# Scores two units ahead of values, and a GpSimd select for the first layer's causal mask in the second attention pass

## Chip, cores and metric

One core of a Trainium2 chip runs the whole program in one launch. The metric is device time in microseconds (us), the median of several runs; lower is better.

## What is computed

Two pre-norm transformer layers over x of 1 x 2048 x 256 (f32), each an attention of 16 heads of 16 and a mixture of experts, each added to x. Both attentions are causal; only the second has a position bias:

```python
scores = jnp.einsum('bhtd,bhsd->bhts', q, k) * scale          # layer 0
causal = jnp.triu(jnp.full((Tn, Tn), neg, dtype=scores.dtype), k=1)
probs = jax.nn.softmax(scores + causal, axis=-1)
y = jnp.einsum('bhts,bhsd->bhtd', probs, v)
...
scores = jnp.where(causal[None, None], -jnp.inf, scores)      # layer 1
scores = scores + _alibi_bias(S)[None]
```

Outputs are f32. The feed-forward halves (a merged-expert mixture in layer 0, a top-2 mixture with a shared expert in layer 1) are not touched.

## The kernel before

x stays in SBUF. A layer projects queries, keys and values in four blocks of 512 tokens, cuts queries and keys into three bfloat16 parts that go through DRAM into the stacked tiles `q_stack` and `k_stack`, runs attention, then the output product and the mixture.

Attention works on four groups of four heads, in two passes.

- **Pass A** finds each query's largest score. A step (`step_mm`, L830) is a score product of 128 queries by 512 keys or less into one of three PSUM banks; VectorE takes the maximum of it (`step_max`, L1099). Where the tile touches the diagonal, a second product of a triangle of large negative numbers with the identity (L834) masks it. After the steps of a block of 512 queries comes a row step: the maxima are transposed (L811), copied (L1110) and cut into three parts by GpSimd (`split_max`, L588 to L596), which sends them by three DMAs (L600) into rows of `q_stack`, so that pass B's product subtracts the maximum. There are 140 maximum steps and four row steps in a group.
- **Pass B** goes by units: a block b of 512 queries and a tile j of 128 keys, four heads. `scores` makes transposed scores in two halves of two heads (L846) in PSUM banks 0 to 3; ScalarE takes the exponential of each half (L700) into one of four half-slots of `probs`; `values` (L862) multiplies the four heads' probabilities with `v_all`, summing over the block's tiles in one PSUM bank. At the last tile VectorE reads the sums out, divides and transposes (`output`, L1116 to L1127), and GpSimd stores the block (`store_y`, L607). A group has 40 units, a layer 160. The last four tiles of a block touch the diagonal; their widths are 512, 384, 256 and 128. In these 64 units a layer, `scores` adds for each head a mask product of 128 columns (L850).

Before pass B starts, pass A's first 24 steps run beside the projections. Both passes then interleave: steps of one group of pass A beside units of the group before. One list, `SCHEDULE`, is made when the program is built, by a planner that advances modelled clocks of TensorE, VectorE and ScalarE: it places a pass A step when that is ready, else the next segment of pass B. Segments stand as scores of unit k+1, then values of unit k. TensorE runs this list in order. VectorE and GpSimd run `SIDE_ORDER`, the steps and the outputs of it, in order too: a GpSimd instruction that waits holds back all that is behind it. SyncE's queue follows the same list for its loads. In the last units of a layer no pass A step is left, and output products (L881) stand between the units.

`work`, 8192 f32 a partition, holds the four half-slots in columns 0 to 4095; columns 5120 to 8191 hold `qk_p`, the parts on their way to DRAM. After the row step of the first group's last block GpSimd also adds a bias to x, one instruction for each block (`add_row`, L565).

Of the kernel before, what the change touches and what calls it, by code (L numbers as in the profile page):

```python
# [123 lines left out]
NBLK = NG * NB  # L124
ROWS_NS = 8500
# [3 lines left out]
def schedule():  # L129
# [15 lines left out]
    segments = [("scores", 0, 0), ("scores", 0, 1)]  # L145
    for k in range(NG * NU):
        segments += [("scores", k + 1, 0), ("scores", k + 1, 1)] if k + 1 < NG * NU else []
        segments.append(("values", k))
# [50 lines left out]
def side_order():  # L199


    order, waiting = [], None
    for event in SCHEDULE:
        if event[0] == "values":
            if waiting is not None:
                order.append(waiting)
                waiting = None
            k = event[1]
            b, j, _ = UNITS[k % NU]
            if j == TPB * (b + 1) - 1:  # L210
                waiting = ("output", k // NU * NB + b)
        elif event[0] == "step":
            order.append(event)
            if waiting is not None:
                order.append(waiting)
                waiting = None
    order.append(waiting)
    return order
# [34 lines left out]
def two_layers(nc, x, attn_w0, attn_w1, columns, rows, gate_up0, down0, merge0, dominant0,  # L253
               w1, w2, b2, sw1, sw2, place_q, place_k, ones, expert_of_row, out):
    with ExitStack() as ctx:
# [19 lines left out]
        probs = work[:, 0:4096].rearrange("p (s k c) -> p s k c", s=4, k=2)  # L275
# [95 lines left out]
        at_exp = sems("at_exp", 2)  # L371
        at_pv = sems("at_pv", 2)
# [41 lines left out]
        def _(sp):  # L414
# [78 lines left out]
            for l in range(2):  # L493
# [15 lines left out]
                for what, n in SIDE_ORDER:  # L509
# [6 lines left out]
                    elif A_STEPS[n % NA][0] == "row":  # L516
                        blk = n // NA * NB + A_STEPS[n % NA][1]
                        if blk < NB - 1:
                            sp.wait_ge(a_row[l][blk % 2], 48 * (blk // 2 + 1))
                            for b in ((0, 1), (2,), (3,))[blk]:  # L520
                                load_parts(1, b, b + 1, at_stack[l][1])
                        elif blk == NB + 1:
                            sp.wait_ge(a_split[l], blk + 1)
                            if l == 1:
                                sp.wait_ge(down_mm[0], NT // 2)
                            load_mix(l)
# [15 lines left out]
        def _(pool):  # L542
# [65 lines left out]

            for l in range(2):
# [19 lines left out]
                for what, n in SIDE_ORDER:  # L629
                    if what == "output":  # L630
                        if n == NBLK - 1:
                            ln_root_of(2 * l + 1, 0)
                        store_y(l, n)
                    elif A_STEPS[n % NA][0] == "row" and n >= EARLY:
                        split_max(l, n)
                        if n // NA == 0 and A_STEPS[n][1] == NB - 1:
                            for b in range(NB):
                                add_row(l, 2 * l + 1, b, ln_xn[2 * l], TPB * (b + 1))
# [8 lines left out]
        def _(act):  # L647
# [34 lines left out]
            for l in range(2):  # L682
# [11 lines left out]
                for k in range(NG * NU):  # L694
                    w = UNITS[k % NU][2]
                    for hh in range(2):
                        act.wait_ge(at_score[l], 2 * k + hh + 1)
                        if hh == 0 and k >= 2:
                            act.wait_ge(at_pv[l], k - 1)
                        act.activation(probs[:, (2 * k + hh) % 4, :, 0:w], psum[:, 2 * hh:2 * hh + 2, 0:w], ACT.Exp).then_inc(at_exp[l], 1)  # L700
# [49 lines left out]
        def _(pe):  # L750
# [86 lines left out]
            def scores(l, k, hh):  # L837
# [6 lines left out]
                for h in (2 * hh, 2 * hh + 1):  # L844
                    diag = j >= TPB * b
# [7 lines left out]
            def values(l, k):  # L853
# [6 lines left out]
                pe.wait_ge(at_exp[l], 2 * k + 2)  # L860
                for h in range(G):
                    last = pe.matmul(psum[32 * h:32 * h + HD + 1, O_BANK, TB - w:TB], v_all[:, j, G * grp + h, :],  # L862
                                     probs[:, (2 * k + h // 2) % 4, h % 2, 0:w], start=(j == 0), stop=(j == TPB * (b + 1) - 1),
# [164 lines left out]
        def _(dve):  # L1028
# [249 lines left out]
            for l in range(2):  # L1278
# [11 lines left out]
                for what, n in SIDE_ORDER:  # L1290
                    if what == "step":
                        if n >= EARLY:
                            step_max(l, n)
                        continue
                    if n == NBLK - 1:
# [119 lines left out]
```

## Time and profile before

| | us |
|---|---|
| median of three runs | 1402.87 |
| lowest and highest | 1398.38, 1407.25 |
| the profiled execution, its own time | 1405.89 |
| its span, first to last instruction | 1404.1 |
| busy in the span: TensorE, VectorE, ScalarE, GpSimd | 1338.7, 1019.4, 664.0, 218.8 |

Layer 0's pass B runs from 75.7 us (first L846) to about 537 us, layer 1's from 762 to about 1217 us. TensorE's records overlap, since a matmul's end is modelled: what one costs is the distance from start to start, or its piece of the chain that ended last, which cuts overlaps out. An "idle" with a releaser says which instruction of which engine ended the wait. A wait that stands at a weight load (PEld) is no idle time of the array while an earlier matmul still streams.

### The profile page before, as it was taken

The numbers are of one execution on the slowest core, as the hardware profiler recorded it, in microseconds if no ns is written. First come the engines' busy times: TensorE is split into PE (matmuls) and PEld (weight loads), VectorE is DVE, ScalarE is ACT, GpSimd is POOL, SyncE is SP. The second block draws the span as 40 slices with busy tenths as digits, with TensorE's granted clock in tenths as the row PEclk, the third lists the DMA queues.
The fourth block names the chain that finished last, engine by engine and source line by source line (L and its number), as shares of the span: only waits on it lengthen the run. The fifth ranks groups of instructions, "written<-read, shape, count | busy, mean of one in ns | idle before, by whom it ended". The sixth has DMA issues, their size and how long they took to land.

```text
span 1404.1 us, 20003 instructions
## 1 busy us (share of the span) xinstructions
PE 1338.7 (95%) x7768; PEld 602.9 (43%) x7768; DVE 1019.4 (73%) x2093; ACT 664.0 (47%) x826; POOL 218.8 (16%) x362
## 2 busy tenths in 40 slices
PE   6899999999999999999999999999999999999998
PEld 4433334333333344656465333433333333465565
DVE  5699889898889624445358998998898892386655
ACT  3334465666666663121324355566566667522121
POOL 3411411211111100000123105102102201100000
PEclk9989899999999999999999999999999999999999
DMA  6551026005000000100226210450060000100000
GB/s 180 147 129 27 1 51 121 5 5 91 13 5 9 5 4 5 42 1 1 68 76 146 66 28 5 99 92 6 15 101 6 1 12 5 35 1 15 15 16 16
DMA packets 39705, 58.53 MB, mean 42 GB/s; under 512 B 11848, under 2 KB 30536, under 8 KB 39368
## 3 DMA queue, kind: packets, MB, share of 16 engines
q1 hardware_dynamic: 35002, 52.66, 16.5%
q0 software_dynamic: 4608, 4.60, 1.3%
q8 instruction: 61, 1.00, 0.3%
q14 instruction: 34, 0.28, 0.1%
HBM read 37.96 MB, written 14.68 MB: 37 GB/s over the span
## 4 chain that ended last, share of the span: by engine, by line
PE 84%; DVE 12%; issue 1%; ACT 1%; POOL 1%; DMA 1%; DVEq 0%; POOLq 0%
PE psum L862 19%; PE psum L830 17%; PE psum L846 16%; PE psum L950 9%; PE psum L930 6%; DVE mx L1099 6%; PE psum L938 3%; PE psum L788 3%; PE psum L881 2%; PE psum L850 2%; PE psum L796 2%; PE psum L834 2%; DVE area L1116 1%; PE psum L894 1%; DVE work L1248 1%
## 5 line engine op out<-in xcount | busy, mean ns | idle before, releaser
L1099 DVE TENSOR_REDUCE mx<-psum 128x1 f32<-128x512 f32 (+3 forms) x1120 | 680.0, 667 | 58.0 <-PE psum L830 32.7
L700 ACT ACTIVATE work<-psum 128x1024 f32<-128x1024 f32 (+3 forms) x640 | 541.8, 893 | 379.2 <-PE psum L846 239.1
L830 PE MATMUL psum<-k_stack,q_stack 108*128 108x512 bf16 (+7 forms) x1280 | 389.8, 360 | 14.7 <-DVE mx L1099 13.4
L846 PE MATMUL psum<-q_stack,k_stack 99*128 99x512 bf16 (+7 forms) x1280 | 347.9, 353 | 1.7 <-ACT work L700 1.3
L862 PE MATMUL psum<-work,v_all 128*17 128x512 f32 (+3 forms) x2560 | 297.4, 537 | 6.8 <-DVE area L1116 6.1
L830 PEld LDWEIGHTS psum<-k_stack,q_stack 96*128 96x128 bf16 (+1 forms) x1280 | 115.3, 99 | 296.8 <-DVE mx L1099 235.9
L846 PEld LDWEIGHTS psum<-q_stack,k_stack 99*128 99x128 bf16 (+1 forms) x1280 | 118.4, 99 | 147.1 <-ACT work L700 60.3
L950 PE MATMUL psum<-w_mix,work 128*128 128x256 f32 x512 | 122.2, 403 | 1.8 <-DVE work L1248 1.8
L950 PEld LDWEIGHTS psum<-w_mix,work 128*128 128x128 f32 x512 | 103.4, 203 | 18.2 <-DVE work L1248 2.4
L834 PE MATMUL psum<-tri,ident_bf 128*128 128x128 bf16 x512 | 102.0, 225 | 0.0
L850 PE MATMUL psum<-ident_bf,tri 128*128 128x128 bf16 x512 | 99.1, 219 | 0.0
L1138 DVE TENSOR_TENSOR xs<-psum,xs 128x512 f32<-128x512 f32 x32 | 22.1, 691 | 94.6 <-PE psum L881 47.5
L930 PE MATMUL psum<-xT,w_mix 128*128 128x512 f32 x192 | 87.9, 603 | 1.2 <-DVE work L1239 1.2
L862 PEld LDWEIGHTS psum<-work,v_all 128*17 128x17 f32 x2560 | 42.5, 95 | 100.6 <-issue 57.8
L588 POOL TENSOR_TENSOR area<-area,zeros 16x128 bf16<-16x128 f32 x32 | 14.2, 444 | 438.3 <-DVE area L1110 438.3
L938 PE MATMUL psum<-xT,w_mix 128*128 128x512 f32 x160 | 79.6, 625 | 0.0
L1248 DVE TENSOR_TENSOR work<-psum,work 128x512 f32<-128x512 f32 x56 | 38.6, 690 | 49.6 <-PE psum L917 49.3
L570 POOL TENSOR_TENSOR rstd<-lnt,neg_half 128x4 f32<-128x4 f32 x16 | 16.3, 1017 | 305.0 <-DVE lnt L1045 305.0
L788 PE MATMUL psum<-xT,w_attn 128*128 128x512 f32 x128 | 62.9, 629 | 0.7 <-ACT xT L651 0.7
L721 ACT ACTIVATE work<-psum,cols 128x512 f32<-128x512 f32 x32 | 22.0, 687 | 85.6 <-DVE work L1248 44.5
L1222 DVE SCALAR_TENSOR_TENSOR xs<-q_stack,rt,xs 128x256 f32<-128x256 f32 x128 | 60.9, 519 | 1.0
L607 POOL DMA_DIRECT2D xT<-area x32 | 18.1, 566 | 275.5 <-DVE area L1127 275.5
(109 smaller groups left out, 926.8 us busy)
## 6 DMA issues: line engine op xcount, KB each, us to landing
q_parts<-work SPq DMA_DIRECT2D x32, 192.0 KB, 2.7
k_parts<-work SPq DMA_DIRECT2D x32, 192.0 KB, 3.1
xT<-area POOLq DMA_DIRECT2D x32, 128.0 KB, 2.5
q_stack<-q_parts SPq DMA_DIRECT2D x16, 192.0 KB, 3.2
k_stack<-k_parts SPq DMA_DIRECT2D x16, 192.0 KB, 3.7
q_stack<-q_parts SPq DMA_DIRECT2D x4, 768.0 KB, 9.4
k_stack<-k_parts SPq DMA_DIRECT2D x4, 768.0 KB, 18.2
xs<-x SPq DMA_DIRECT2D x4, 512.0 KB, 7.7
```

Of the source, the lines that this page charges most:

```text
L700: act.activation(probs[:, (2 * k + hh) % 4, :, 0:w], psum[:, 2 * hh:2 * hh + 2, 0:w], ACT.Exp).then_inc(at_exp[l], 1)
L788: last = pe.matmul(psum[:, bank, :], w_attn[:, which, k, m * P:(m + 1) * P], xT[:, k, b * TB:(b + 1) * TB], start=(k == 0), stop=(k == KD ...
L830: last = pe.matmul(dst, q_stack[0:KA[l], par, i // TPB, h0 + h, i % TPB * P:(i % TPB + 1) * P], k_stack[0:KA[l], par, s0 // TB, h0 + h, s0 ...
L834: last = pe.matmul(dst[:, w - P:w], ident_bf[:, :], tri[:, :], start=False, stop=True)
L846: last = pe.matmul(psum[:, h, 0:w], k_stack[0:KB[l], grp % 2, j // TPB, h, j % TPB * P:(j % TPB + 1) * P], q_stack[0:KB[l], grp % 2, b, h, ...
L850: last = pe.matmul(psum[:, h, 0:P], tri[:, :], ident_bf[:, :], start=False, stop=True)
L862: last = pe.matmul(psum[32 * h:32 * h + HD + 1, O_BANK, TB - w:TB], v_all[:, j, G * grp + h, :], probs[:, (2 * k + h // 2) % 4, h % 2, 0:w ...
L930: last = pe.matmul(psum[:, HID_BANKS[2 * (n % 2) + s], :], w[:, k, m * P:(m + 1) * P], xb(k), start=(k == 0), stop=(k == KD - 1))
L938: last = pe.matmul(psum[:, HID_BANKS[n % 4], :], w, xb(k), start=(k == 0), stop=(k == KD - 1))
L950: last = pe.matmul(dst, hidden[:, m, c0:c0 + P], w[:, m, :], start=(m == 0), stop=(m == mm - 1))
L1099: V.tensor_reduce(mx[:, h0:h0 + nh, i, s0 // TB], slot[:, 0:nh * w].rearrange("p (h c) -> p h c", h=nh), AX.X, ALU.max).then_inc(a_max[l], 1)
L1222: V.scalar_tensor_tensor(row, b2_rows[:, e, :], rt[:, 5, q, e:e + 1], row, ALU.mult, ALU.add).then_inc(b2_add, 1)
```

## The change

`LEAD = 2`: the segments stand as scores of unit k+2, then values of unit k. `probs` has eight half-slots and takes all of `work`, so it lies over `qk_p`: ScalarE waits before unit 2 until all parts are stored, and otherwise for the values of four units before instead of two. In layer 0, `scores` makes no mask product. For each diagonal unit GpSimd gets an entry `select` in its order, at the place of the unit's second score half: for each half it waits for the exponential and sets to zero, in place, the first 128 columns' probabilities whose key lies behind the query (`affine_select`, 128 partitions by two heads of 128 columns). `values` of such a unit waits for both. Layer 1 keeps its mask products and has no selects. The bias additions are put one behind each row step of the second group.

```diff
 
 NSTEP = NG * NA
 NBLK = NG * NB
+LEAD = 2
+SLOTS = 8
 ROWS_NS = 8500
 OUT_NS = 2000
 
...
             return step_end[n - 1] + 400
         return step_end[n - 3] if n >= 3 else 0.0
 
-    segments = [("scores", 0, 0), ("scores", 0, 1)]
+    segments = [("scores", k, hh) for k in range(LEAD) for hh in range(2)]
     for k in range(NG * NU):
-        segments += [("scores", k + 1, 0), ("scores", k + 1, 1)] if k + 1 < NG * NU else []
+        segments += [("scores", k + LEAD, 0), ("scores", k + LEAD, 1)] if k + LEAD < NG * NU else []
         segments.append(("values", k))
     for seg in segments:
         k = seg[1]
...
             b, j, _ = UNITS[k % NU]
             if j == TPB * (b + 1) - 1:
                 waiting = ("output", k // NU * NB + b)
+        elif event[0] == "scores" and event[2] == 1 and UNITS[event[1] % NU][1] >= TPB * UNITS[event[1] % NU][0]:
+            order.append(("select", event[1]))
         elif event[0] == "step":
             order.append(event)
             if waiting is not None:
...
         k_stack = sb("k_stack", [P, 2, NB, G, TB], BF16)
         v_all = sb("v_all", [P, NT, H, HD + 1])
         work = sb("work", [P, 8192])
-        probs = work[:, 0:4096].rearrange("p (s k c) -> p s k c", s=4, k=2)
+        probs = work[:, :].rearrange("p (s k c) -> p s k c", s=SLOTS, k=2)
         qk_p = work[:, 5120:8192].bitcast(BF16).rearrange("p (s r c) -> p s r c", s=4, r=3)
         hidden = work[:, 0:MMAX * TB].rearrange("p (m c) -> p m c", m=MMAX)
         act_outs = [work[:, at:at + 2 * TB].rearrange("p (s c) -> p s c", s=2) for at in (3072, 5120)]
...
         at_place = sems("at_place", 2)
         at_score = sems("at_score", 2)
         at_exp = sems("at_exp", 2)
+        at_select = sem("at_select")
         at_pv = sems("at_pv", 2)
         at_ofree = sems("at_ofree", 2)
         at_dve = sems("at_dve", 2)
...
                             load_stack(l, n // NB + 2)
                         elif l == 0 and n == NBLK - 1:
                             sp.wait_ge(at_yn[l], NBLK)
-                    elif A_STEPS[n % NA][0] == "row":
+                    elif what == "step" and A_STEPS[n % NA][0] == "row":
                         blk = n // NA * NB + A_STEPS[n % NA][1]
                         if blk < NB - 1:
                             sp.wait_ge(a_row[l][blk % 2], 48 * (blk // 2 + 1))
...
                 r0 = 64 * (grp % 2)
                 pool.wait_ge(at_yn[l], blk + 1)
                 pool.dma_start(yT[r0:r0 + 64, grp // 2, b * TB:(b + 1) * TB], y_n[0:P:2, b % 2, :]).then_inc(at_y[l][b % 2], 16)
+
+            def select(k):
+
+                for hh in range(2):
+                    pool.wait_ge(at_exp[0], 2 * k + hh + 1)
+                    p = probs[:, (2 * k + hh) % SLOTS, :, 0:P]
+                    pool.affine_select(out=p, in_=p, compare_op=ALU.is_ge, fill=0.0, base=0,
+                                       pattern=[[0, 2], [1, P]], channel_multiplier=-1).then_inc(at_select, 1)
 
             for l in range(2):
                 if l == 0:
...
                         if n == NBLK - 1:
                             ln_root_of(2 * l + 1, 0)
                         store_y(l, n)
+                    elif what == "select":
+                        if l == 0:
+                            select(n)
                     elif A_STEPS[n % NA][0] == "row" and n >= EARLY:
                         split_max(l, n)
-                        if n // NA == 0 and A_STEPS[n][1] == NB - 1:
-                            for b in range(NB):
-                                add_row(l, 2 * l + 1, b, ln_xn[2 * l], TPB * (b + 1))
+                        if n // NA == 1:
+                            b = A_STEPS[n % NA][1]
+                            add_row(l, 2 * l + 1, b, ln_xn[2 * l], TPB * (b + 1))
                 if l == 1:
                     for b in range(NB):
                         if b:
...
 
                 for k in range(NG * NU):
                     w = UNITS[k % NU][2]
+                    if k == SLOTS // 4:
+                        for n in range(4):
+                            act.wait_ge(pj_out[l][n], 32 * NB)
                     for hh in range(2):
                         act.wait_ge(at_score[l], 2 * k + hh + 1)
-                        if hh == 0 and k >= 2:
-                            act.wait_ge(at_pv[l], k - 1)
-                        act.activation(probs[:, (2 * k + hh) % 4, :, 0:w], psum[:, 2 * hh:2 * hh + 2, 0:w], ACT.Exp).then_inc(at_exp[l], 1)
+                        if hh == 0 and k >= SLOTS // 2:
+                            act.wait_ge(at_pv[l], k - SLOTS // 2 + 1)
+                        act.activation(probs[:, (2 * k + hh) % SLOTS, :, 0:w], psum[:, 2 * hh:2 * hh + 2, 0:w], ACT.Exp).then_inc(at_exp[l], 1)
 
                 def hidden_rows(b):
                     if l == 0:
...
                 if k:
                     pe.wait_ge(at_exp[l], 2 * (k - 1) + hh + 1)
                 for h in (2 * hh, 2 * hh + 1):
-                    diag = j >= TPB * b
+                    diag = l == 1 and j >= TPB * b
                     last = pe.matmul(psum[:, h, 0:w], k_stack[0:KB[l], grp % 2, j // TPB, h, j % TPB * P:(j % TPB + 1) * P],
                                      q_stack[0:KB[l], grp % 2, b, h, TB - w:TB],
                                      start=True, stop=not diag)
...
                     if blk:
                         pe.wait_ge(at_ofree[l], blk)
                 pe.wait_ge(at_exp[l], 2 * k + 2)
+                if l == 0 and j >= TPB * b:
+                    pe.wait_ge(at_select, 2 * (TPB * blk + j - TPB * b + 1))
                 for h in range(G):
                     last = pe.matmul(psum[32 * h:32 * h + HD + 1, O_BANK, TB - w:TB], v_all[:, j, G * grp + h, :],
-                                     probs[:, (2 * k + h // 2) % 4, h % 2, 0:w], start=(j == 0), stop=(j == TPB * (b + 1) - 1),
+                                     probs[:, (2 * k + h // 2) % SLOTS, h % 2, 0:w], start=(j == 0), stop=(j == TPB * (b + 1) - 1),
                                      skip_group_check=True)
                 last.then_inc(at_pv[l], 1)
 
...
                         if n >= EARLY:
                             step_max(l, n)
                         continue
+                    if what == "select":
+                        continue
                     if n == NBLK - 1:
 
                         for pair in range(EARLY_OUTS):
```

## Rows read from the trace of the kernel before

**Rows 1.** The page, chain that ended last: shares by engine, then by line.

```profile
PE 84%; DVE 12%; issue 1%; ACT 1%; POOL 1%; DMA 1%; DVEq 0%; POOLq 0%
PE psum L862 19%; PE psum L830 17%; PE psum L846 16%; PE psum L950 9%; PE psum L930 6%; DVE mx L1099 6%; PE psum L938 3%; PE psum L788 3%; PE psum L881 2%; PE psum L850 2%; PE psum L796 2%; PE psum L834 2%; DVE area L1116 1%; PE psum L894 1%; DVE work L1248 1%
```

**Rows 2.** Windows: stretch, length, busy time of PE, PEld, DVE, ACT, POOL; clock, DMA.

```profile
270.00:280.00 10.00, 10.00 (x92) 4.72 (x90) 8.10 (x15) 5.37 (x8) 4.28 (x11) 1.00 0.02 3
310.00:320.00 10.00, 10.00 (x63) 3.26 (x62) 9.52 (x17) 5.81 (x6) 0.00 (x0) 1.00 0.01 2
```

**Rows 3.** Chain in order of time, 262 to 286 us: start, length, what.

```profile
270.45 0.22 PE psum L846
270.67 0.06 PE psum L850
...
272.39 0.98 PE psum L862 x8
...
275.62 0.21 PE psum L811
...
277.16 0.77 PE psum L862 x8
...
279.40 0.56 PE psum L862 x8
...
281.92 0.34 PE psum L862 x8
...
283.18 0.69 DVE mx L1099
```

**Rows 4.** Timeline of VectorE, same stretch; in brackets idle before, and releaser.

```profile
273.79 0.69 DVE L1099 TENSOR_REDUCE mx<-psum 128x1 f32<-128x512 f32 x1 [0.35 <-PE psum L834]
...
278.29 4.62 DVE L1099 TENSOR_REDUCE mx<-psum 128x1 f32<-128x512 f32 x7 [0.32 <-PE psum L830]
```

**Rows 5.** Groups by line and shape, 200 to 480 us: busy, mean ns, idle.

```profile
L1099 DVE TENSOR_REDUCE mx<-psum 128x1 f32<-128x512 f32 x299 | 187.4, 683 | 13.8 <-PE psum L830 10.9 <-PE psum L834 2.0
L850 PE MATMUL psum<-ident_bf,tri 128*128 128x128 bf16 x176 | 34.1, 219 | 0.0
```

**Rows 6.** Waits, 200 to 480 us: total us, times, longest.

```profile
PEld psum L862 <- issue: 18.1, 63, 0.4
PEld psum L862 <- ACT work L700: 5.7, 19, 0.4
```

**Rows 7.** Groups by line, GpSimd, whole span.

```profile
L547 POOL TENSOR_SCALAR_AFFINE_SELECT ident<-ident 128x128 f32<-128x128 f32 x1 | 0.3, 292 | 0.2 <-POOL zeros L545 0.2
L565 POOL TENSOR_TENSOR xs<-xs,brow 128x1024 f32<-128x1024 f32 x12 | 27.9, 2346 | 11.6 <-DVE xn L1065 7.7 <-DVE area L1065 3.8
```

**Rows 8.** Timeline: one row step, its cut on GpSimd and its three DMA issues.

```profile
483.11 0.28 PE L811 MATMUL psum<-ident,nmax 128*16 128x128 f32 x1
...
483.80 0.45 POOL L588 TENSOR_TENSOR area<-area,zeros 16x128 bf16<-16x128 f32 x1 [13.28 <-DVE area L1110]
...
486.57 1.48 POOL L600 DMA_DIRECT2D q_stack<-area  x3 [0.29 <-POOL area L596]
```

**Rows 9.** Timeline: row step of the second group's third block, values of unit 41.

```profile
220.28 0.27 PE L811 MATMUL psum<-ident,nmax 128*16 128x128 f32 x1
...
223.52 0.84 PE L862 MATMUL psum<-work,v_all 128*17 128x384 f32 x8
```

**Rows 10.** Chain in order of time behind that row step, 214 to 234 us.

```profile
223.00 6.16 DVE mx L1099 x10
229.16 0.63 DVE area L1116
...
229.84 1.05 PE psum L862 x8
```

**Rows 11.** Windows (as rows 2) in a stretch that VectorE paces, first group.

```profile
120.00:122.00 2.00, 1.37 (x4) 0.30 (x4) 2.00 (x4) 0.00 (x0) 1.50 (x3) 1.00 0.04 8
...
124.00:126.00 2.00, 2.00 (x10) 0.67 (x8) 2.00 (x5) 0.00 (x0) 0.00 (x0) 0.50 0.86 203
```

## The prediction, made before the changed kernel ran

> **What bounds the kernel.** I read the chain that ended last first, because it says which engine's work ends late: TensorE has 84% of it, VectorE 12%, GpSimd and DMA 1% each [rows 1]. The mask products that the change touches (L850) are 2% of it. TensorE's share of busy time would not say this, since its records overlap; so next I read the chain in order of time in a stretch of diagonal units [rows 3]. There it runs over TensorE alone from 262 us to 283 us, and each mask product is a piece of 0.06 us between score pieces of 0.22 us. The reader is to see that in such a stretch nothing but TensorE's order decides.
>
> The windows say where that holds. With diagonal units in it, a stretch of 10 us has VectorE busy 8.10 us; with whole units and many pass A steps it has 9.52 [rows 2]. VectorE's own timeline confirms the first: between runs of maxima it idles 0.35 and 0.32 us, each time released by a product of TensorE [rows 4]. So TensorE is the bound where the masks are, and VectorE is close behind: from 200 to 480 us the large maxima alone keep it busy for 187.4 us and wait 13.8 us [rows 5]. In the first group it is the bound outright: at 120 us TensorE is busy 1.37 of 2 us and VectorE all of it, and two windows later the granted clock is 0.50, the 1.2 GHz level [rows 11].
>
> **The change, part by part.**
>
> *Mask products.* Layer 0 has 64 diagonal units of four heads: 256 products go. One costs 0.06 us on the chain [rows 3] (its record of 219 ns [rows 5] overlaps the next); 270.73 less 270.45 less 0.22 says the same, and I use 0.057: 14.6 us, 0.91 us for a block's four units. That is the upper bound of the gain; the lower one is nothing, where VectorE paces. 13 of the 16 blocks lie in stretches like rows 3 or behind the last pass A step: 11.9 us. VectorE has to follow, and its idle pieces of 0.35, 0.32 and others allow most of 0.91 us a block; I take 85%, 10.1 us. The three other blocks are the first group's, paced by VectorE: I take 30% of 2.7 us, 0.8 us. Together 10.9 us.
>
> The Trainium skill has another price: "TensorE: Matmul & The Clock Gate", section on the back-to-back issue gap, gives about 81 ns for a matmul of 128 columns in a stream of weight loads and matmuls. By it the 256 products would be 20.7 us (an estimate from that page). The row has 0.06 us and is this kernel's, so it decides.
>
> *Scores two units ahead.* Scores of unit k+1 already wait for the exponential of unit k, since they use the same PSUM banks, and stand in front of values k. So values never wait longest on ScalarE: their weight loads wait 5.7 us on it in 280 us, at most 0.4 us, as long as those that wait for nothing visible [rows 6]. PSUM still holds one unit, so scores do not run freer. I price the gain at nothing; the cover is the score halves that stand in between. A small loss is likely: where a block's sum must be read out (L1116) before the next block's values, what stands between them on TensorE at a group's start is scores of width 256 instead of 384, 4 x 0.055 = 0.22 us less cover. Three such places in each of two layers are 1.3 us, and with the first units I take 1.5 us (0 to 3). ScalarE's wait for the stored parts falls into the first group's wait for its rows and costs nothing; without that cover it would be under 1 us, once a layer.
>
> *Selects.* 128 instructions of 2 x 128 columns. The one row of this operation is 292 ns for 128 columns [rows 7]; so the bounds are 0.29 us (columns free) and 0.58 us (twice). I take 0.51, near the upper end, as the columns are twice as many and in two pieces: 1.02 us a unit, 65 us on an engine that is busy 219 of 1404 us. Most are hidden: values k stand behind scores k+2, which wait for the exponential of unit k+1, at least 0.7 us after that of unit k.
>
> They are not hidden behind a row step. GpSimd's order is strict, and in `SIDE_ORDER` with a lead of two a select stands right behind a row step at five places (before units 41, 62, 80, 102 and 120). A row step takes GpSimd from 0.69 us after its TensorE piece for 4.25 us, three DMA issues among it [rows 8]: it is free at 4.94 us, the select is done at 5.96. I walk TensorE's order to the values that need it.
>
> - Units 80 and 120: row 0.21, nine steps at 0.22, scores of half of 512, of 384 and of 256 (0.44, 0.66, 0.44), values 0.56 and 0.34: 4.6 us. Wait 1.4 us; since VectorE's maxima slow that walk, I take 1.0 each (0 to 1.5).
> - Units 62 and 102: eleven steps and more values, over 6 us. No wait.
> - Unit 41: the row step now carries one moved bias addition (2.31 to 2.35 us, [rows 7]), so the select is done at 8.3 us. The walk is 0.21, six steps, 0.33 + 0.44 + 0.22 of scores, values 0.34 and 0.98: 3.8 us; in the trace, with values 41 one place earlier, it is 3.24 us [rows 9]. Wait 4.5 us. Part of it is lost time anyway: behind this row step the chain goes over ten maxima for 6.16 us and the sum's read-out, for which TensorE waits until 229.84 [rows 10]. I take 3.0 on the path (1.5 to 4.5).
>
> That makes 5.0 us (1.5 to 7.5). What is late next behind values 41 is the products of pass A, then the maxima. Moving the bias additions removes 7 us of GpSimd work behind the first group's last row step; what stood behind it there is not due until the next group: nothing gained.
>
> *Sum.* -10.9 + 1.5 + 5.0 = -4.4 us. Against the profiled execution, 1405.89 us, that is 1401.5; that execution lies 3.0 us above the median of the runs shown, so from 1402.87 I forecast 1398.5 us.
>
> **Rivals.**
>
> 1. *All masks on the path.* TensorE alone decides, the waits fall into slack: 1402.87 - 14.6 = 1388.3 us. For it: rows 3 show each mask in the chain. Against: VectorE's 12% of the chain, and the first group.
> 2. *VectorE takes it.* What TensorE saves it spends waiting for a free bank of pass A, and the selects' waits fall into the same slack: gain 3, loss 3 to 5, about 1404 us. For it: 9.52 of 10 us busy in the stretches between [rows 2]. Against: idle 0.35 and 0.32 just where masks are [rows 4].
> 3. *GpSimd's queue holds TensorE (slower).* If values came within 1 us of the row step at all five places, each would wait about 5 us, plus 2.35 at unit 41: 27 us of loss, and 1402.87 - 10.9 + 1.5 + 27 = 1420.5 us. It decides from an average wait of 1.9 us at the five places (9.4 us, what is left of the gain). For it: the order is strict and 4.25 us long [rows 8], and a long wait can bring the 1.2 GHz clock, as at 124 us [rows 11]. Against: at four of five places the walk is 4.6 us or more.
> 4. *Masks dearer than their piece.* By the gap between a score product's start and the next, were a weight load exposed in it, 0.08 us instead of 0.057: 20.5 us, 75% of it gained, 15.4 - 6.5: 1394 us. Against: rows 3 have 0.06 throughout. The page named above is the only support.
>
> That the change does nothing is excluded: 256 instructions go from the order that sets the end.
>
> **How the numbers follow.** Forecast 0.46 (1393 to 1402.5), rival 1 0.16, rival 2 0.20, rival 3 0.14, rival 4 0.04. The likeliest gives 1398.5 us. The range goes down to rival 1 with some 2 us of the runs' own spread (1398.4 to 1407.3), 1386, and up past rival 2 and a good half of the way to rival 3, where the bounds of waits and selects end with little of the masks gained: 1412. That leaves out less than 2 in 10. One per cent, 14 us, is about what a measurement of this kernel can tell from no change. Faster by more needs under 1388.8: half of rival 1 and a little of rival 4, 0.11. Slower by more, over 1416.9: most of rival 3, 0.10. Within: 0.79.
>
> **What would show it.** L850 with 256 records; the select with a mean of 0.42 to 0.58 us; weight loads of L862 waiting for GpSimd some 5 to 7 us in total, the longest, near 4 us, at unit 41; VectorE busier than 8.10 of 10 us in diagonal stretches and with a larger share of the chain; layer 1's attention as long as before within 2 us. I am wrong if a select takes 1 us or more, if waits for selects come at most diagonal units and not at row steps alone, or if layer 1, which loses no instruction, moves by more than 5 us.

## The result, and the profile after

The changed kernel takes 1408.32 us (median of 20 runs, 1402.26 to 1410.47), the kernel before beside it 1405.35 us (20 runs, 1398.28 to 1410.96). The ratio is 1.0035 [1.0021, 1.0049]: slower by 4.9 us [3.0, 6.9], where 4.4 us less were forecast. On another chip the unchanged comparison gave 1.0070 [1.0048, 1.0091]. Executions of one kernel differ in their mean granted clock (0.969 to 0.976 in the later runs of before; 0.966 to 0.968 in 18 of the 20 after, 0.975 in two), so before has four traces and after three; each experiment has one.

What was to go went, and the chain leans more on VectorE than in [rows 1]. The page's chain that ended last, shares by engine and by line:

```profile
PE 79%; DVE 15%; issue 2%; POOL 2%; ACT 2%; DMA 0%; DVEq 0%; POOLq 0%
PE psum L883 18%; PE psum L849 16%; PE psum L865 14%; DVE mx L1120 9%; PE psum L971 8%; PE psum L951 6%; PE psum L959 3%; PE psum L807 3%; PE psum L902 2%; PE psum L815 2%; PE psum L853 2%; ACT work L719 1%; PE psum L915 1%; PE psum L783 1%; DVE work L1269 1%
```

Lines moved: L865 are the scores (L846 before), L883 the values, L849 and L853 pass A, L619 the select, L1120 the maxima, L1137 the read-out of a block's sum. Groups by line, whole span (busy us, mean ns | idle before):

```profile
L619 POOL TENSOR_SCALAR_AFFINE_SELECT work<-work 128x256 f32<-128x256 f32 x128 | 50.6, 410 | 157.5 <-ACT work L719 156.5
L869 PE MATMUL psum<-ident_bf,tri 128*128 128x128 bf16 x256 | 49.6, 219 | 0.0
```

A select is 0.41 us, between the bounds of 0.29 and 0.58, and the mask products are layer 1's 256. Windows that answer [rows 2], moved with the stretches, which come some 6 us later here; the diagonal one first:

```profile
276.00:286.00 10.00, 10.00 (x79) 3.92 (x77) 8.67 (x17) 5.46 (x9) 8.99 (x18) 1.00 0.01 2
316.00:326.00 10.00, 10.00 (x66) 3.29 (x63) 9.58 (x17) 5.51 (x7) 1.63 (x4) 1.00 0.00 0
```

VectorE went from 8.10 to 8.67 of 10 us in the diagonal stretch: it followed. The waits (us in total, times, longest) show where the loss sits:

```profile
PE psum L883 <- POOL work L619: 5.1, 3, 3.4
DVE lnt L1071 <- POOL rstd L575: 19.8, 10, 9.6
```

The first row is the wait that the prediction priced: three times, 3.37 us at unit 41 and 0.85 us each at units 80 and 120. The second is not in the prediction: VectorE's wait for a root (1 over a square root, for a layer norm) of GpSimd. In the trace of before that row is:

```profile
DVE lnt L1050 <- POOL rstd L570: 11.4, 10, 1.2
```

**The stages.** I cut the span at the starts of the read-outs, from VectorE's timeline (L1116 before, L1137 after; 16 a layer, numbered from 0). "Between" runs from layer 0's last read-out to layer 1's first; then come layer 1's read-outs and the end.

| us | start to 2 | 2 to 4 | 4 to 14 | 14 to 15 | between | layer 1 | end | span |
|---|---|---|---|---|---|---|---|---|
| before, mean of 4 traces | 175.25 | 54.42 | 264.63 | 41.15 | 248.61 | 431.39 | 186.89 | 1402.35 |
| its lowest, highest | 173.66, 176.91 | 53.39, 55.49 | 264.61, 264.65 | 41.15, 41.15 | 247.53, 250.91 | 431.32, 431.47 | 186.84, 186.94 | 1399.5, 1404.1 |
| after, first trace | 178.68 | 59.41 | 256.06 | 41.59 | 251.23 | 430.69 | 183.54 | 1401.2 |
| after, second | 176.69 | 57.82 | 255.99 | 41.58 | 255.24 | 431.11 | 186.87 | 1405.3 |
| after, third | 179.74 | 57.85 | 256.02 | 41.58 | 255.14 | 431.17 | 186.90 | 1408.4 |

From read-out 4 to 14, before repeats to 0.04 us and after gains 8.6 us; the prediction's terms make 5.8 us there (ten blocks at 0.78 us of masks, less 2.0 us of waits). It is given back in two places: +3.4 to +5.0 us from 2 to 4, and +0.4 us from 14 to 15 with +2.6 to +6.6 us between the attentions. Read-out 2 also comes 1.4 to 4.5 us later. Layer 1 moved by under 1 us.

**Place one, unit 41.** Timeline of after around the second group's third row step:

```profile
220.02 0.27 PE L830 MATMUL psum<-ident,nmax 128*16 128x128 f32 x1
...
223.71 1.05 PE L883 MATMUL psum<-work,v_all 128*17 128x512 f32 x8 [0.83 <-DVE area L1137]
223.76 1.48 POOL L605 DMA_DIRECT2D q_stack<-area  x3 [0.30 <-POOL area L601]
...
225.26 2.35 POOL L570 TENSOR_TENSOR xs<-xs,brow 128x1024 f32<-128x1024 f32 x1
...
227.56 0.76 POOL L619 TENSOR_SCALAR_AFFINE_SELECT work<-work 128x256 f32<-128x256 f32 x2
...
228.46 0.88 PE L883 MATMUL psum<-work,v_all 128*17 128x384 f32 x8 [3.37 <-POOL work L619]
...
229.93 0.69 DVE L1120 TENSOR_REDUCE mx<-psum 128x1 f32<-128x512 f32 x1 [3.60 <-PE psum L849]
```

The select stands behind three DMA issues and the moved bias addition (2.35 us). TensorE waits 3.37 us, and with it VectorE, 3.60 us. Windows of the same stretch (columns as [rows 2]; the third figure from the end is the granted clock):

```profile
226.00:228.00 2.00, 0.00 (x0) 0.00 (x0) 0.32 (x1) 0.00 (x0) 2.00 (x3) 1.00 1.00 184
228.00:230.00 2.00, 1.54 (x10) 0.45 (x11) 0.07 (x1) 0.00 (x0) 1.99 (x6) 0.78 1.04 137
230.00:232.00 2.00, 2.00 (x6) 0.60 (x4) 1.31 (x2) 1.02 (x1) 0.33 (x1) 0.50 0.97 129
...
234.00:236.00 2.00, 2.00 (x6) 0.70 (x5) 1.40 (x3) 1.02 (x1) 0.00 (x0) 0.51 1.11 158
236.00:238.00 2.00, 2.00 (x23) 1.09 (x22) 1.76 (x3) 1.11 (x2) 0.00 (x0) 1.00 1.04 135
```

While TensorE idles the clock is still granted in full; then it runs at 0.50, the 1.2 GHz level, until 236 us. Summed over 2 us windows as length x 2 x (1 - clock), that is 6.8 us at half clock, which costs half of it again. In the second and third trace of after it is 3.4 us, behind the same wait of 3.37 us. Read-out 3 to 4 takes 8.29 us in all four traces of before, 15.14 us in the first of after, 13.55 and 13.58 us in the others; 8.29 + 3.37 + 6.8/2 = 15.1 and 8.29 + 3.37 + 3.4/2 = 13.4 account for them.

**Place two, the end of layer 0.** Timeline of after; L575 is the root for the next norm, which stands in GpSimd's order at layer 0's last output:

```profile
523.86 0.17 DVE L1066 TENSOR_SCALAR lnt<-mv 128x4 f32<-128x4 f32 x1
...
527.23 0.40 POOL L619 TENSOR_SCALAR_AFFINE_SELECT work<-work 128x256 f32<-128x256 f32 x1 [30.00 <-ACT work L719]
...
531.39 1.77 PE L883 MATMUL psum<-work,v_all 128*17 128x384 f32 x24
531.84 0.77 POOL L619 TENSOR_SCALAR_AFFINE_SELECT work<-work 128x256 f32<-128x256 f32 x2 [0.31 <-ACT work L719]
532.57 1.04 POOL L575 TENSOR_TENSOR rstd<-lnt,neg_half 128x4 f32<-128x4 f32 x1
533.64 0.17 DVE L1071 TENSOR_TENSOR lnt<-rstd 128x4 f32<-128x4 f32 x1 [9.61 <-POOL rstd L575]
...
535.74 0.71 DVE L1137 STREAM_TRANSPOSE area<-psum 128x512 f32<-128x512 f32 x1
535.88 0.72 PE L783 MATMUL psum<-ident,xn 128*128 128x128 f32 x4 [2.72 <-DVE xn L1086]
```

Its input is there at 524.03 us, but four units' selects stand ahead of it and wait for their exponentials, so it starts at 532.57 us. TensorE has finished the last values at 533.16 us and waits 2.72 us for the norm. Read-out 15 (535.74 us) stands behind the norm in VectorE's order, so this delay is part of the stage from read-out 14 to 15. In the kernel before the same root ran at once, and the transposes followed the values without a gap:

```profile
524.06 1.03 POOL L570 TENSOR_TENSOR rstd<-lnt,neg_half 128x4 f32<-128x4 f32 x1 [27.25 <-DVE lnt L1045]
...
534.74 0.66 PE L764 MATMUL psum<-ident,xn 128*128 128x128 f32 x4
```

Behind it the clock is at half for 10.2 us (first trace) and 6.8 us (the other two), in before for 3.4 us.

The Trainium skill bears on both places. "Perfetto Trace Analysis", in its section on TensorE's instructions, says that GPSIMD works strictly first in, first out: the 9.61 us of the root's user agree. Its page "TensorE: Matmul & The Clock Gate", section on HAM oscillation, tells of matmuls that start at the low clock after each wait, and its section on terms prices throttled time at half: the 1.6 us between 15.14 and 13.55 us, for 3.4 us more at half clock (1.7 by that rule, an estimate), agree.

### The profile page after: what moved, and what is told of

Its sections match the earlier page's. It is cut to its first block, busy times and chain, and to the rows that moved or that the text cites. A ratio compares the mean times of both kernels' runs of the same rounds, so it can differ in the third digit from the quotient of the medians.

```text
span 1401.2 us, 19681 instructions
## 1 busy us (share of the span) xinstructions
PE 1320.9 (94%) x7512; PEld 584.6 (42%) x7512; DVE 1018.7 (73%) x2093; ACT 663.4 (47%) x826; POOL 269.2 (19%) x490
## 4 chain that ended last, share of the span: by engine, by line
PE 79%; DVE 15%; issue 2%; POOL 2%; ACT 2%; DMA 0%; DVEq 0%; POOLq 0%
PE psum L883 18%; PE psum L849 16%; PE psum L865 14%; DVE mx L1120 9%; PE psum L971 8%; PE psum L951 6%; PE psum L959 3%; PE psum L807 3%; PE psum L902 2%; PE psum L815 2%; PE psum L853 2%; ACT work L719 1%; PE psum L915 1%; PE psum L783 1%; DVE work L1269 1%
## 5 line engine op out<-in xcount | busy, mean ns | idle before, releaser
L1120 DVE TENSOR_REDUCE mx<-psum 128x1 f32<-128x512 f32 (+3 forms) x1120 | 679.5, 667 | 56.6 <-PE psum L849 27.4
L849 PE MATMUL psum<-k_stack,q_stack 108*128 108x512 bf16 (+7 forms) x1280 | 393.0, 359 | 17.4 <-DVE mx L1120 15.2
L865 PE MATMUL psum<-q_stack,k_stack 99*128 99x512 bf16 (+7 forms) x1280 | 341.2, 353 | 2.2 <-ACT work L719 1.4
L883 PE MATMUL psum<-work,v_all 128*17 128x512 f32 (+3 forms) x2560 | 296.7, 536 | 13.2 <-DVE area L1137 7.2
L849 PEld LDWEIGHTS psum<-k_stack,q_stack 96*128 96x128 bf16 (+1 forms) x1280 | 116.9, 99 | 296.5 <-DVE mx L1120 232.2
L865 PEld LDWEIGHTS psum<-q_stack,k_stack 99*128 99x128 bf16 (+1 forms) x1280 | 115.1, 99 | 154.9 <-ACT work L719 63.3
L971 PE MATMUL psum<-w_mix,work 128*128 128x256 f32 x512 | 115.9, 388 | 1.8 <-DVE work L1269 1.8
L971 PEld LDWEIGHTS psum<-w_mix,work 128*128 128x128 f32 x512 | 99.0, 195 | 16.2 <-DVE work L1269 2.4
L853 PE MATMUL psum<-tri,ident_bf 128*128 128x128 bf16 x512 | 101.1, 224 | 0.0
L883 PEld LDWEIGHTS psum<-work,v_all 128*17 128x17 f32 x2560 | 42.9, 95 | 109.4 <-issue 62.8
L1159 DVE TENSOR_TENSOR xs<-psum,xs 128x512 f32<-128x512 f32 x32 | 22.1, 690 | 87.8 <-PE psum L902 46.8
L619 POOL TENSOR_SCALAR_AFFINE_SELECT work<-work 128x256 f32<-128x256 f32 x128 | 50.6, 410 | 157.5 <-ACT work L719 156.5
L575 POOL TENSOR_TENSOR rstd<-lnt,neg_half 128x4 f32<-128x4 f32 x16 | 16.3, 1017 | 278.2 <-DVE lnt L1066 278.2
```

Of the source, the lines that this page charges most:

```text
L849: last = pe.matmul(dst, q_stack[0:KA[l], par, i // TPB, h0 + h, i % TPB * P:(i % TPB + 1) * P], k_stack[0:KA[l], par, s0 // TB, h0 + h, s0 ...
L853: last = pe.matmul(dst[:, w - P:w], ident_bf[:, :], tri[:, :], start=False, stop=True)
L865: last = pe.matmul(psum[:, h, 0:w], k_stack[0:KB[l], grp % 2, j // TPB, h, j % TPB * P:(j % TPB + 1) * P], q_stack[0:KB[l], grp % 2, b, h, ...
L971: last = pe.matmul(dst, hidden[:, m, c0:c0 + P], w[:, m, :], start=(m == 0), stop=(m == mm - 1))
L1120: V.tensor_reduce(mx[:, h0:h0 + nh, i, s0 // TB], slot[:, 0:nh * w].rearrange("p (h c) -> p h c", h=nh), AX.X, ALU.max).then_inc(a_max[l], 1)
```

## The experiments

The theory: the masks give what was forecast, and GpSimd's order takes it back at two places, each made worse by the clock behind it. That is the queue theory of the expectations. Its rivals: the lead of two costs it (lead theory), or the selects cost beyond their waits (select theory).

**e1_bias_back.** The bias additions back where they were:

```diff
-                        if n // NA == 1:
-                            b = A_STEPS[n % NA][1]
-                            add_row(l, 2 * l + 1, b, ln_xn[2 * l], TPB * (b + 1))
+                        if n // NA == 0 and A_STEPS[n][1] == NB - 1:
+                            for b in range(NB):
+                                add_row(l, 2 * l + 1, b, ln_xn[2 * l], TPB * (b + 1))
```

> The changed kernel with one part undone: the four bias additions of GpSimd stand together behind the first group's last row step again, as in the kernel before. Queue theory (the loss is two waits of TensorE on GpSimd's order, at unit 41 and at the end of layer 0): the wait at unit 41, 3.4 us idle and a fall of the clock behind it, shrinks by the 2.35 us of the addition to about 1 us, and the clock does not fall; the place costs 1 instead of 6.8 us, so about 5 to 6 us less than the changed kernel: about 1403, 0.998 of the kernel before. Lead theory (the lead of two and its order cost the time): no change, 1.0035 of before. Select theory (selects at most diagonal units, or GpSimd slowing VectorE): no change beyond 2 us.

1409.44 us, 1.0035 [1.0013, 1.0057]. Timeline at unit 41:

```profile
225.82 0.77 POOL L619 TENSOR_SCALAR_AFFINE_SELECT work<-work 128x256 f32<-128x256 f32 x2
...
226.74 0.84 PE L883 MATMUL psum<-work,v_all 128*17 128x384 f32 x8 [1.08 <-POOL work L619]
```

The wait falls from 3.37 to 1.08 us, no 2 us window near it is below a clock of 1.00, and read-out 3 to 4 takes 9.65 us: the moved addition alone cost 3.9 to 5.5 us there. The median does not show it: the queue theory had 0.998. The runs lie in two groups, five near 1409.6 us (clock 0.965 or 0.966) and four from 1400.7 to 1401.5 us (0.970); the profiled one, of the longer group, takes 259.28 us between the attentions, with 13.6 us at half clock behind the late root.

**e2_root_first.** In layer 0 the root goes ahead of the last block's four selects:

```diff
-                        if n == NBLK - 1:
+                        if n == NBLK - 1 and l == 1:
...
+                            if n == NG * NU - TPB:
+                                ln_root_of(2 * l + 1, 0)
```

> The changed kernel with one instruction of GpSimd moved: the root of the next layer norm's first block stands ahead of the last four selects of layer 0 instead of behind them. Queue theory: VectorE gets the root some 8 us earlier, the transposes follow the last values at once, TensorE's wait of 2.7 us and the clock fall behind it go: about 4.7 us less than the changed kernel, about 1403.5, 0.9987 of the kernel before. Lead theory and select theory: no change, 1.0035 of before.

1404.72 us, 1.0023 [1.0006, 1.0040]. VectorE's longest wait for a root is 1.2 us again, read-out 14 to 15 takes 39.06 instead of 41.58 us, and 250.59 us lie between the attentions, against 251.2 to 255.2 us in after. Read-out 3 to 4 stays at 13.56 us. The ratio is above the 0.9987 expected.

**e3_both.** Both edits.

> Both of the two moves: the bias additions as in the kernel before, and the root ahead of the last four selects. Queue theory: the two gains add up, 10 to 11 us less than the changed kernel: about 1398, 0.993 to 0.996 of the kernel before; that is the saving of the mask products (about 11 us) less the waits of about 1 us at units 41, 80 and 120. Lead theory and select theory: at or above the kernel before, 1.000 to 1.004.

1399.51 us (1397.63 to 1400.34), 0.9984 [0.9970, 0.9998]: now below the kernel before, but by 2 us and not by the queue theory's 0.993 to 0.996; the lead theory's 1.000 to 1.004 are missed too. The root, and what followed it:

```profile
518.33 1.04 POOL L575 TENSOR_TENSOR rstd<-lnt,neg_half 128x4 f32<-128x4 f32 x1 [26.89 <-DVE lnt L1068]
...
527.30 0.65 PE L785 MATMUL psum<-ident,xn 128*128 128x128 f32 x4
```

It runs as soon as it may, and TensorE goes on without a gap. Against the mean of the three traces of after, e3 is 4.4 us shorter from 2 to 4 (53.92), 2.5 from 14 to 15 (39.06) and 1.6 between (252.25), 8.5 us in all; the ratios of after lie 0.5 to 0.9% above that of e3, on other chips. The spans of all executions of e1, e2 and e3, on one chip, average 1404.1, 1401.4 and 1397.5 us: against e3 the late root (e1) costs 6.6 us, the addition at unit 41 (e2) 3.9 us.

**e4_lead_alone.** The lead and its eight half-slots only: masks stay in layer 0, no selects, bias as before.

```diff
-                        if l == 0:
-                            select(n)
+                        pass
...
-                    diag = l == 1 and j >= TPB * b
+                    diag = j >= TPB * b
...
-                if l == 0 and j >= TPB * b:
-                    pe.wait_ge(at_select, 2 * (TPB * blk + j - TPB * b + 1))
```

> The kernel before with the lead of two, eight half-slots and the longer wait of ScalarE alone: mask products kept in both layers, no selects, bias additions as before. Queue theory: the lead is worth nothing and costs 0 to 3 us: 1.000 to 1.002 of the kernel before. Lead theory: it carries most of the loss, and 6 to 12 us more, since the masks' saving is not there to hide it: 1.005 to 1.010.

1407.48 us, 1.0053 [1.0036, 1.0069]. The ratio is in the range of the lead theory and above that of the queue theory. By stages its trace (span 1403.7) is 1.4 us over the mean of before: +5.2 to read-out 2 (180.41), -0.4, -1.3 (263.29), -1.6 (39.52), -0.2 (248.43), -0.3 in layer 1; a block's values stand one unit later, so its early read-outs come later and the last ones catch up. The median says more, 7.4 us. The difference is in which executions occur: on this chip 19 of 26 of before had a clock of 0.975 or 0.976 (one 0.974), all six of e4 0.969 to 0.973, and the trace is e4's shortest, while the traces of before are of executions longer than its median here. Each execution's span and clock split that: span x clock is what it would take at full clock, if time at half clock counts as half (an estimate), and the rest is lost to the clock. On this chip e4 has 1365.6 + 40.3 us and before 1362.9 + 35.9 us in the mean: the lead adds 2.6 us of work and waits, and 4.4 us of clock. Which stage would show it is not seen here.

**e5_no_mask_no_select.** As e4, with the masks out too; the edit against e4:

```diff
-                    diag = j >= TPB * b
+                    diag = l == 1 and j >= TPB * b
```

> The kernel before with the lead of two, and the mask products of layer 0's second pass left out with nothing in their place (so layer 0 attends to later keys too, and its numbers are not the reference's); no selects, bias additions as before. It is the saving of the masks without GpSimd's part. Queue theory: 11 us less in layer 0's attention than the lead alone (end of it at 526 to 527 us where the lead alone has 537.3), and 2 to 3 us less than both moves together, whose selects still wait behind row steps at units 41, 80 and 120. Select theory (the selects cost beyond their waits, by slowing VectorE): 6 us or more less than both moves together.

1400.32 us, 0.9990 [0.9977, 1.0004]. It differs from e4 by the masks alone: 52.78 against 54.07 us from 2 to 4, 255.31 against 263.29, 38.79 against 39.52: 10.0 us less, 0.80 us a block in the ten blocks from 4 to 14. The selects cost after only 0.7 us more than e5 there (256.02). But 257.00 us lie between the attentions, so even without any wait for a select that stage can be long, and the ratio is not below that of e3, where 2 to 3 us less were expected.

**e6_rows_behind.** e3, and GpSimd's cut of a row of maxima goes behind the selects of its cluster of diagonal units:

```diff
+        if order[at][0] == "step" and order[at][1] >= NA and order[at - 1][0] == order[at + 1][0] == "select":
+            last = max(i for i in range(at + 1, at + 6) if order[i][0] == "select" and order[i][1] <= order[at + 1][1] // TPB * TPB + TPB - 1)
+            order.insert(last, order.pop(at))
...
-                for what, n in SIDE_ORDER:
+                for what, n in POOL_ORDER:
```

> Both moves, and GpSimd's part of a row step stands behind the selects of its cluster at the five places where it stood among them (before units 41, 62, 80, 102 and 120). Queue theory: the last waits of values on GpSimd go, 2 to 3 us less than both moves together in the attention of layer 0, at the level of the run without masks and selects; 0.996 to 0.998 of the kernel before. Clock theory (what remains is where the clock falls between the two layers, not waits): within 1 us of both moves together.

1396.46 us (1395.24 to 1400.28), 0.9959 [0.9939, 0.9978], about 5.7 us under the kernel before and the best of all. The timeline at unit 41:

```profile
222.73 0.41 POOL L632 TENSOR_SCALAR_AFFINE_SELECT work<-work 128x256 f32<-128x256 f32 x1 [0.30 <-ACT work L734]
...
225.73 0.84 PE L898 MATMUL psum<-work,v_all 128*17 128x384 f32 x8
...
228.18 0.45 POOL L606 TENSOR_TENSOR area<-area,zeros 16x128 bf16<-16x128 f32 x1
...
230.97 1.49 POOL L618 DMA_DIRECT2D q_stack<-area  x3 [0.30 <-POOL area L614]
```

The selects are done before the values need them, the row is cut after, and its later arrival holds nobody: read-out 3 to 4 takes 8.51 us and 4 to 14 255.33, as in e5 without selects. No wait of TensorE for a select is left in the list.

**e7_lead_one.** e3 with scores one unit ahead and four half-slots, as before:

```diff
-LEAD = 2
-SLOTS = 8
+LEAD = 1
+SLOTS = 4
...
```

> Both moves, but scores run one unit ahead on four half-slots, as in the kernel before: selects without the lead. Cover theory (the lead is needed to hide a select): values of a diagonal unit stand right behind the scores that wait for the same exponential, so each waits for 0.41 us of select and two hand-overs, 0.5 us where no step of pass A stands between; 64 units, a third to all of them: 10 to 35 us more than both moves together, 1.006 to 1.02 of the kernel before. Lead theory (the lead costs what the run of the lead alone lost, and is not needed): 3 to 7 us less than both moves together, 0.993 to 0.996.

1423.07 us, 1.0156 [1.0133, 1.0179]. Waits:

```profile
PE psum L882 <- POOL work L619: 18.3, 9, 3.6
```

Nine waits for selects, 18.3 us, where after has three and 5.1; read-out 4 to 14 takes 276.70 us, 20.7 more than e3, with half clock behind four of the waits there. That is inside the 10 to 35 us of the cover theory, but not by its mechanism: six of the nine waits stand behind the three DMA issues of a row step and one behind the bias additions, 0.5 to 3.6 us each, and the short waits at a third or more of the 64 units did not come. So the lead, which costs time by itself (e4), is the selects' cover where GpSimd has a row step ahead of them.

**b1_before_again, b4_before_third, b5_before_fourth.** The kernel before, unchanged.

> The kernel before once more, for a second trace of it. Its times on two chips lie in groups some 4 to 8 us apart, each with a granted clock of its own. Clock theory: two executions of one kernel differ by several us in the stage between the two attentions and in the last mixture, with the clock lower there, and agree within 2 us in layer 1's attention. If they differ in the attention stages as much, comparisons of single traces by stage are worth little.

> The kernel before, unchanged, for a trace of an execution in its shorter group (near 1399 us, mean granted clock 0.975), since both traces of it so far are of executions of 1405 us at 0.972. Theory (the same work under another clock): the four attention and feed-forward stages run the same instructions, and the 6 us between the groups is time at half clock that lies in the first 180 us or between the two attentions; from the read-out of block 4 to that of block 14 it takes 264.6 us again (within 0.1), and layer 1's attention 431.4. Rival (a different order of waits): a stage that had full clock throughout, as block 4 to block 14, differs by over 1 us.

> As the run before it: the kernel before once more. If the execution falls in the shorter group, its half-clock time is under 70 us where the two traces so far have 78.6 and 78.7; block 4 to block 14 takes 264.6 us in either group by the theory of the clock, and by the rival differs by over 1 us.

Spans 1403.5, 1399.5 and 1402.3 us: the table's first rows. From read-out 4 to 15, in layer 1's attention and behind it they repeat to 0.15 us or better, as the theory of the clock has it; the difference lies before read-out 4 and between the attentions. Half-clock time over the span is 80.0, 79.9, 76.6 and 79.9 us in the four traces. An execution near 1399 us with a clock of 0.975 did not come up, so what its trace would show stays open.

**b2_after_again, b3_after_third.** The changed kernel again.

> The changed kernel once more, for a second trace of it: 18 of its 20 times lie near 1408 us at a granted clock of 0.967, and the one with a trace at 1402.9 and 0.975. Queue theory: the wait at unit 41 (output of the second group's first block some 15 us behind the output ahead of it, where the runs without it have 8.5 to 9.7) and the one at layer 0's end are in this trace too. Clock theory: what makes this execution longer than the traced one lies in the stages between the attentions and in the last mixture, at the lower clock, and not in the attention stages behind the first group.

> As the run above, a third trace. If the place of the two waits and their lengths agree within 0.2 us with the first trace, they belong to the program's order; if the clock behind them falls for different lengths, the cost of a wait is its idle time plus a share that changes from execution to execution.

1408.9 and 1410.13 us, 1.0070 [1.0048, 1.0091] and 1.0073 [1.0049, 1.0097]. Half-clock time is 89.4 and 92.9 us, 10 and 14 us more than before's mean, but 69.6 us in the first trace, which is of one of the two short executions. Both waits stand in all three traces with the same length (3.37 and 9.6 us). What varies is the clock behind them and between the attentions.

## Why the prediction was wrong

It forecast -4.4 us and got about +4.9. All executions, each split by its own clock as for e4 (means in us, an estimate):

| kernel (executions) | span | at full clock | lost to the clock |
|---|---|---|---|
| before, by chip (26, 24, 8 on the same chip, 6) | 1398.9, 1400.2, 1401.5, 1397.4 | 1362.9, 1363.4, 1362.7, 1362.7 | 35.9, 36.8, 38.7, 34.7 |
| e4: lead alone (6) | 1405.8 | 1365.6 | 40.3 |
| e5: lead, no masks, no selects (10) | 1398.8 | 1354.8 | 44.1 |
| e6: e3, row cuts behind selects (7) | 1395.0 | 1355.2 | 39.9 |
| e3: after with both moves (12) | 1397.5 | 1356.8 | 40.8 |
| e2: late root moved, addition at unit 41 left (12) | 1401.4 | 1359.8 | 41.6 |
| e1: addition moved, late root left (9) | 1404.1 | 1358.2 | 45.9 |
| after (20, then 4 and 3 on another chip) | 1406.4, 1407.0, 1408.3 | 1361.6, 1360.2, 1361.8 | 44.8, 46.8, 46.5 |

Where both kernels ran on one chip with their clocks on record (the last values of their rows), after is 0.9 to 2.4 us shorter than before at full clock, and loses 12 us more to the clock. The sum has no term for the clock. By the prediction's own steps:

- **Masks, -10.9.** Right: e5 against e4 gives -10.0 us from read-out 2 to 15 (10.1 taken), and 0.80 us a block, 88% of the 0.91 us, where 85% was taken. Rival 2 (VectorE takes it) is out.
- **Selects' price, 0.51 us.** Measured 0.41, between its bounds. Their waits at units 80 and 120 were 0.85 us each (1.0 taken), at 62 and 102 none, as said; e5 against after leaves 0.7 us for them.
- **Unit 41, 3.0 us on the path: mis-sized.** The GpSimd side was right: the row piece is at 220.02 us, the selects end at 228.32, 8.3 us later as worked out. The wait was even shorter than thought, 3.37 instead of 4.5 us, in part since values of unit 40 had themselves waited 0.83 us for a read-out. But the step "part of it is lost time anyway" failed: e6, where that wait is gone, takes 8.51 us from read-out 3 to 4, so all of it was on the path, and 1.7 to 3.3 us of slow clock came on top. Measured against e6: 5.0 to 6.6 us, above the bound of 4.5. [Rows 11] had shown the 1.2 GHz level and rival 3 named it, yet no term carried it.
- **The bias addition "nothing gained".** No run shows a gain, and it carried most of that loss: e1 gets 3.9 us or more of it back.
- **The end of layer 0: not in the sum.** This step failed outright. I looked for values that wait for a select behind a row step, and not for what stands behind selects that wait. Four units' selects, waiting, stood ahead of the root. e2 and e3 give 2.5 us from 14 to 15, and between the attentions the three traces without the late root and with selects (e2, e3, e6) average 251.0 us, the three of after 253.9: 2.9 us more, 5.4 in all. Of the 2.9 us the scatter of that stage, e5's 257.00 with the root in time and e1's 259.28 without, leave the size uncertain; the executions of e1 against e3 say 6.6 us for the place, 1.4 at full clock and 5.1 of clock.
- **Lead, +1.5 (0 to 3): mis-sized.** e4's trace shows +1.4 by stages, but its ratio of 1.0053 [1.0036, 1.0069] is +7.4 us, above the bound. Some 2.6 us of it is there at full clock; the rest is lost to the clock, and e3 and e6, which keep the lead, lose as much (40 to 41 us against 35 to 39 in before). Why executions with the lead have the lower clock stays open.

By stages the terms, -10.0 + 1.4 + (5.0 to 6.6) + 0.7 + 5.4, make +2.5 to +4.1 us, but they hold single traces. By the ratios of the runs, each to before on its own chip: the lead +7.4 (e4), the masks -8.8 (e5 less e4), the selects with both moves -0.8, no more than the scatter (e3 less e5), and GpSimd's order at the two places +7.1 to +12.5 (after less e3). These steps follow one another, so they add up to what after measured, +4.9 to +10.3 us. Before's own medians differ by chip (1398.9 to 1405.35 us), after's little (1408.32 to 1410.13), so such a sum over chips is good to some us only: on the chip of the result, where before was slowest and its clocks are not on record, the lead may have cost less. In the main the lead took most of the masks' saving, and the two places made the kernel slower than before. Rival 3 had the right kind of loss and the wrong places: the selects' idle time is 5.1 us, well under its point of 9.4, and it is the clock and the root that carried it over. What was said of layer 1 held. None of the three signs of being wrong came: they watch the selects, and not what stands behind them. That 1408.32 us lies inside the range to 1412 is luck, since its upper end was for masks that give little.

## What to carry to other kernels

When an instruction that waits is added to an in-order engine, list both who waits for it and everything that stands behind it to the end of the stage, unrelated work too: a root of 1 us stood 8.5 us behind four units' selects. Price a new wait of TensorE at its idle time plus what the clock takes behind it, and move long work that is not due yet (a bias addition, the cut of a row) behind the short and due: that took the ratio from 1.0035 (on another chip 1.0070) to 0.9959. Where executions differ by several us, compare stages cut at the same instructions, since those with a full clock repeat to hundredths, and split every execution's time by its granted clock: one trace of e4 hid a loss that six executions show.

## What the runs showed of the hardware

The same 3.37 us of idle TensorE was followed once by 6.8 us at half clock and three times (two of after, e2) by 3.4 us, 1.08 us of idle by none (e1, e3), and in e7 2.57 and 2.58 us by 3.4 us each. A stretch with full clock repeated to 0.04 us in 264.6 over four executions, while a stage of about 250 us between the attentions, with half-clock pieces in it, ranged from 247.5 to 259.3 us over all kernels, and from 235.9 to 241.0 us less half of its half-clock time. And a select over two pieces of 128 columns took 0.41 us, only 0.12 us more than over one [rows 7].
